# A recurrent RK4 kernel: 36 instead of 40 products a stage, one column block of the second half computed apart, and the cubic in halves in three stages

**Trace summary.** The page is one execution under the profiler, slowest core; times in us unless marked ns, Lnnn a source line. Parts: engine busy times, 40 slices in busy tenths (PEclk is TensorE's granted clock), DMA queues, the critical chain, the costliest instruction groups (busy, mean ns, idle before and its releaser), DMA issues.

```text
span 1565.5 us, 112181 instructions
## 1 busy us (share of the span) xinstructions
PE 1390.2 (89%) x41237; PEld 1261.1 (81%) x41237; DVE 1409.6 (90%) x12441; ACT 1200.3 (77%) x8073; POOL 1170.6 (75%) x3842
## 2 busy tenths in 40 slices
PE   5888998889989899998989898998989998899987
PEld 5887888888888888888878888888888888788886
DVE  6998999899999999999989989999899999899997
ACT  5777777777777777777777777777777777777776
POOL 4777777777777777777777777777777777777775
DMA  1000000000000000000000000000000000000000
GB/s 50 4 18 18 18 18 5 18 18 18 18 6 16 18 18 18 19 4 18 18 18 18 5 18 18 18 18 11 12 18 18 18 18 5 18 18 18 11 6 16
DMA packets 9820, 25.02 MB, mean 16 GB/s; under 512 B 548, under 2 KB 552, under 8 KB 9272
## 3 DMA queue, kind: packets, MB, share of 16 engines
q1 hardware_dynamic: 9272, 17.86, 4.4%
HBM read 9.47 MB, written 8.39 MB: 11 GB/s over the span
## 4 chain that ended last, share of the span: by engine, by line
DVE 64%; ACT 25%; issue 9%; PE 1%; DMA 0%; ACTq 0%; POOL 0%; DVEq 0%
DVE pre L532 16%; ACT t_hilo L333 15%; DVE t_hilo L500 13%; DVE rough L540 10%; DVE tf_ps L518 5%; ACT tf_ps L336 4%; DVE q_raw L550 4%; DVE q_all L495 4%; DVE r_new L536 4%; DVE tf_ps L515 3%; DVE q_ps L550 2%; DVE y_nat L559 2%; ACT hd L321 2%; DVE t_lo_top L500 2%; ACT q_v L328 1%
## 5 line engine op out<-in xcount | busy, mean ns | idle before, releaser
L248 PE MATMUL g_hi<-t_hilo,w_hi 128*128 128x16 f16 x8192 | 499.8, 177 | 151.7 <-ACT t_hilo L333 134.5
L333 ACT ACTIVATE t_hilo<-rough 128x32 f16<-128x32 f32 x2048 | 390.7, 227 | 260.4 <-DVE rough L540 193.1
L248 PEld LDWEIGHTS g_hi<-t_hilo,w_hi 128*128 128x128 f16 x8192 | 377.0, 106 | 264.0 <-ACT t_hilo L333 236.1
L248 PE MATMUL g_ps<-t_hilo,w_lo 128*128 128x16 f16 x8192 | 478.9, 174 | 2.4 <-issue 2.1
L248 PE MATMUL g_ps<-t_hilo,w_hi 128*128 128x32 f16 x8192 | 408.0, 190 | 1.7 <-issue 1.4
L500 DVE CUSTOM_DVE_ANT_1 t_hilo<-tf_ps,t_hilo 128x32 f16<-128x32 f32 x2048 | 307.4, 187 | 100.7 <-ACT tf_ps L336 34.3
L248 PEld LDWEIGHTS g_ps<-t_hilo,w_lo 128*128 128x128 f16 x8192 | 376.9, 104 | 2.8 <-issue 2.0
L248 PE MATMUL g_low<-t_hilo,w_lo 128*128 128x16 f16 x8192 | 369.5, 174 | 1.2 <-issue 1.2
L248 PE MATMUL g_low<-t_hilo,w_hi 128*128 128x16 f16 x8192 | 369.3, 174 | 0.0
L248 PEld LDWEIGHTS g_ps<-t_hilo,w_hi 128*128 128x128 f16 x8192 | 302.7, 106 | 16.8 <-issue 1.5
L248 PEld LDWEIGHTS g_low<-t_hilo,w_lo 128*128 128x128 f16 x8192 | 297.7, 104 | 1.3 <-issue 1.3
(11 more groups left out here) (83 smaller groups left out, 2717.0 us busy)
## 6 DMA issues: line engine op xcount, KB each, us to landing
x_nat<-in_x SPq DMA_DIRECT2D x32, 256.0 KB
out<-y_nat SPq DMA_DIRECT2D x32, 256.0 KB
c_nat<-in_L_cond_coupling SPq DMA_DIRECT2D x1, 1024.0 KB, 5.7
cond_nat<-in_cond SPq DMA_DIRECT2D x1, 32.0 KB, 5.3
bias_nat<-in_L_cond_bias SPq DMA_DIRECT2D x1, 2.0 KB
```

Source lines behind the costliest of these rows:

```text
L248: return pe.matmul(out, w[:, k, j * P:(j + 1) * P], rhs, start=first, stop=False, skip_group_check=True)
L333: act.activation(t_hi(n, h), half(rough, h), ACT.Tanh, scale=one_over_s).then_inc(th_ready[h], 1)
```

**Old kernel.**

- time, median of 3 runs (lowest to highest): 1567.93 us (1567.01 to 1568.15)
- the profiled execution's own time, its span: 1567.62 us, 1565.5 us
- PE busy: 1390.2 us, 89%
- DVE busy: 1409.6 us, 90%
- ACT busy: 1200.3 us, 77%
- POOL busy: 1170.6 us, 75%
- chain that ended last: DVE 64%, ACT 25%, issue 9%, PE 1%
- granted TensorE clock: 1.000

**Reference program.**

```python
def _derivative(q, p, drive, coupling, bias):
    i_couple = jnp.tanh(q) @ coupling.T
    dq = q - q ** 3 / 3.0 - p + drive + i_couple + bias
    dp = EPSILON * (q + ALPHA - BETA * p)
    return (dq, dp)

def _rk4_step(q, p, drive, coupling, bias):
    dq1, dp1 = _derivative(q, p, drive, coupling, bias)
    dq2, dp2 = _derivative(q + 0.5 * DT * dq1, p + 0.5 * DT * dp1, drive, coupling, bias)
    dq3, dp3 = _derivative(q + 0.5 * DT * dq2, p + 0.5 * DT * dp2, drive, coupling, bias)
    dq4, dp4 = _derivative(q + DT * dq3, p + DT * dp3, drive, coupling, bias)
    q_next = q + DT / 6.0 * (dq1 + 2 * dq2 + 2 * dq3 + dq4)
    p_next = p + DT / 6.0 * (dp1 + 2 * dp2 + 2 * dp3 + dp4)
    return (jnp.clip(q_next, -CLAMP, CLAMP), jnp.clip(p_next, -CLAMP, CLAMP))
...
(_, _), q_trace_tbn = jax.lax.scan(scan_fn, (cond, cond), drive_tbn)
return x + jnp.swapaxes(q_trace_tbn, 0, 1)
```

**Change tried.** The second half's two blocks are treated differently. One of them (PAIR) has top and low in one 32-column product with w_hi, as in the first half; the other (LONE) has them separate, its low terms last. Which block is which alternates with the parity of the stage, and so does the bank. The pair's w_hi products come after the first half's, and only then may the second half close. A stage has 36 products for 40. Besides, the cubic is made in halves in stages 0, 1 and 2 (before: in stage 0), q of every stage lies in one SBUF tile (before: in PSUM but for the last stage), its square in PSUM, and ACT reads q for q1_m, q1_c, q2_v and q2_x without waiting for the cubic.

```diff
--- before.py
+++ after.py
@@ -114,11 +114,10 @@
         rough = sb("rough", [P, J, B])[:, :, :]
-        q_raw = sb("q_raw", [P, J, B])[:, :, :]
+        q_at = sb("q_at", [P, J, B])[:, :, :]
         q_init = sb("q_init", [P, J, B])[:, :, :]
...
         t_lo_top = sb("t_lo_top", [P, 2])
-        sq = sb("sq", [P, J, B])[:, :, :]
         pre = sb("pre", [P, J, B])[:, :, :]
...
@@ -126,19 +125,28 @@
 
-        g_ps0, g_hi1, g_low1 = (ps(name)[:, 0:F] for name in ("g_ps0", "g_hi1", "g_low1"))
-        g_ps0 = g_ps0.rearrange("p (j part b) -> p j part b", j=HJ, part=2)
-        g_top = [g_ps0[:, :, 0, :], g_hi1[:, 0:HF].rearrange("p (j b) -> p j b", j=HJ)]
-        g_low = [g_ps0[:, :, 1, :], g_low1[:, 0:HF].rearrange("p (j b) -> p j b", j=HJ)]
-        tf_bank, q_bank = ps("tf_ps", 2), ps("q_ps", 2)
+        g_ps0 = ps("g_ps0")[:, 0:F].rearrange("p (j part b) -> p j part b", j=HJ, part=2)
+        g_even1_low1_odd1 = ps("g_even1_low1_odd1", 3).rearrange("p (bank c) -> p bank c", bank=3)
+        LONE, PAIR = [J - 1, HJ], [HJ, J - 1]
+        g_lone_top, g_lone_low, g_pair, g_top1, g_low1 = [], g_even1_low1_odd1[:, 1, 3 * B:4 * B], [], [], []
+        for odd in range(2):
+            g_bank = g_even1_low1_odd1[:, 2 * odd, :]
+            lone_at = 0 if odd else 4 * B
+            g_lone_top.append(g_bank[:, lone_at:lone_at + B])
+            g_pair.append(g_bank[:, 2 * B:4 * B].rearrange("p (part b) -> p part b", part=2))
+            tops_at = min(lone_at, 2 * B)
+            g_top1.append(g_bank[:, tops_at:tops_at + 4 * B].rearrange("p (j c) -> p j c", j=HJ)[:, :, 0:B])
+            g_low1.append(g_even1_low1_odd1[:, odd:odd + 2, 3 * B:4 * B])
+        tf_bank, sq_bank = ps("tf_ps", 2), ps("sq_ps")
 
...
 
-        tf_ps, a_ps, q_ps = columns(tf_bank, 0), columns(tf_bank, B), columns(q_bank, 0)
+        tf_ps, a_ps = columns(tf_bank, 0), columns(tf_bank, B)
+        sq_ps = sq_bank[:, 0:F].rearrange("p (j b) -> p j b", j=J)
         xy_ps = ps("xy_ps")
         wt_ps = [tf_bank[:, 0:512], tf_bank[:, 512:1024]]
-        setup_ps = q_bank[:, 0:F + J]
+        setup_ps = sq_bank[:, 0:F + J]
         cond_ps = setup_ps[:, 0:F].rearrange("p (j b) -> p j b", j=J)
...
@@ -176,6 +184,15 @@
             return hd[c % 2][:, s, :, :]
+
+        def g_both(n, j):
+            return g_ps0[:, j, :, :] if j < HJ else g_pair[n % 2]
+
+        def g_top(n, h):
+            return g_top1[n % 2] if h else g_ps0[:, :, 0, :]
+
+        def g_low(n, h):
+            return g_low1[n % 2] if h else g_ps0[:, :, 1, :]
 
...
@@ -241,49 +258,54 @@
 
-            def block_of(h, kh):
-                return [(j, k) for j in range(h * HJ, (h + 1) * HJ) for k in range(kh * HJ, (kh + 1) * HJ)]
-
-            def product(out, w, rhs, j, k, first):
+            def product(out, w, rhs, j, k, first=False):
                 return pe.matmul(out, w[:, k, j * P:(j + 1) * P], rhs, start=first, stop=False, skip_group_check=True)
 
-            def low_of_w(n, h, kh):
-                for j, k in block_of(h, kh):
-                    last = product(g_low[h][:, j % HJ, :], w_lo, t_hilo[n % 2][:, k, 0, :], j, k, h == 0 and j == k == 0)
+            def ks(kh):
+                return range(kh * HJ, (kh + 1) * HJ)
+
+            def top_and_low(n, j, kh):
+                for k in ks(kh):
+                    last = product(g_both(n, j), w_hi, t_hilo[n % 2][:, k, :, :], j, k)
                 return last
 
-            def low_of_t(n, h, kh):
-                for j, k in block_of(h, kh):
-                    product(g_low[h][:, j % HJ, :], w_hi, t_hilo[n % 2][:, k, 1, :], j, k, j == HJ and k == 0)
-
-            def top(n, h, kh):
-                for j, k in block_of(h, kh):
-                    last = product(g_top[h][:, j % HJ, :], w_hi, t_hilo[n % 2][:, k, 0, :], j, k, j == HJ and k == 0)
-                return last
-
-            def top_and_low(n, h, kh):
-                for j, k in block_of(h, kh):
-                    last = product(g_ps0[:, j, :, :], w_hi, t_hilo[n % 2][:, k, :, :], j, k, False)
+            def low_of_w(n, j, kh):
+                for k in ks(kh):
+                    product(g_both(n, j)[:, 1, :], w_lo, t_hilo[n % 2][:, k, 0, :], j, k, j == k == 0)
+
+            def lone_top(n, kh):
+                for k in ks(kh):
+                    product(g_lone_top[n % 2], w_hi, t_hilo[n % 2][:, k, 0, :], LONE[n % 2], k, k == 0)
+
+            def lone_low(n):
+                for k in range(J):
+                    product(g_lone_low, w_hi, t_hilo[n % 2][:, k, 1, :], LONE[n % 2], k, k == 0)
+                for k in range(J):
+                    last = product(g_lone_low, w_lo, t_hilo[n % 2][:, k, 0, :], LONE[n % 2], k)
                 return last
...
                 pe.wait_ge(th_ready[0], n + 1)
-                pe.wait_ge(rough_ready[1], 2 * n + 1)
-                top(n, 1, 0)
+                lone_top(n, 0)
+                low_of_w(n, PAIR[n % 2], 0)
                 pe.wait_ge(q_ready[0], n + 1)
-                low_of_w(n, 0, 0)
+                for j in range(HJ):
+                    low_of_w(n, j, 0)
                 pe.wait_ge(th_ready[1], n + 1)
-                top(n, 1, 1).then_inc(closable[1], 1)
-                low_of_w(n, 0, 1)
+                lone_top(n, 1)
+                low_of_w(n, PAIR[n % 2], 1)
+                for j in range(HJ):
+                    low_of_w(n, j, 1)
                 pe.wait_ge(tl_ready[0], n + 1)
-                top_and_low(n, 0, 0)
+                for j in range(HJ):
+                    top_and_low(n, j, 0)
                 pe.wait_ge(tl_ready[1], n + 1)
-                top_and_low(n, 0, 1).then_inc(closable[0], 1)
-                pe.wait_ge(q_ready[1], n + 1)
-                low_of_t(n, 1, 0)
-                low_of_t(n, 1, 1)
-                low_of_w(n, 1, 0)
-                low_of_w(n, 1, 1).then_inc(rough_ready[1], 1)
+                for j in range(HJ):
+                    last = top_and_low(n, j, 1)
+                last.then_inc(closable[0], 1)
+                top_and_low(n, PAIR[n % 2], 0)
+                top_and_low(n, PAIR[n % 2], 1).then_inc(closable[1], 1)
+                lone_low(n).then_inc(rough_ready[1], 1)
 
...
@@ -333,11 +355,11 @@
                     act.wait_ge(q_ready[h], n + 1)
-                    act.activation(half(tf_ps, h), half(q_raw, h) if k == 0 else half(q_ps, h), ACT.Tanh,
+                    act.activation(half(tf_ps, h), half(q_at, h), ACT.Tanh,
                                    scale=one_over_s).then_inc(tf_ready[h], 1)
 
-            def square(dst, src):
-                act.activation(dst, src, ACT.Square, scale=one_over_s).then_inc(sq_ready, 1)
+            def square():
+                act.activation(sq_ps, q_at, ACT.Square, scale=one_over_s).then_inc(sq_ready, 1)
 
...
@@ -346,7 +368,7 @@
                     act.wait_ge(rn_ready, step)
-                square(q_ps, q_raw)
+                square()
                 act.wait_ge(q_clipped, step + 1)
...
@@ -358,27 +380,25 @@
                 tanhs(n + 1, 1)
-                square(sq, q_ps)
-                act.wait_ge(a_ready[1], n + 2)
-                scaled(t["q1_m"], q_ps, TWICE_R2[2]).then_inc(q1_m_ready, 1)
-                scaled(t["q1_c"], q_ps, 1.0).then_inc(q1_c_ready, 1)
+                square()
+                scaled(t["q1_m"], q_at, TWICE_R2[2]).then_inc(q1_m_ready, 1)
+                scaled(t["q1_c"], q_at, 1.0).then_inc(q1_c_ready, 1)
                 if s == 4 and c + 1 < NCH:
...
                 tanhs(n + 2, 2)
-                square(sq, q_ps)
+                square()
                 act.wait_ge(q1_c_ready, step + 1)
...
                 scaled(t["z"], t["eq"], THIRD).then_inc(z_ready, 1)
-                act.wait_ge(a_ready[1], n + 3)
-                scaled(t["q2_v"], q_ps, R_GAIN[3]).then_inc(q2_v_ready, 1)
-                scaled(t["q2_x"], q_ps, Q2_SHARE).then_inc(q2_x_ready, 1)
+                scaled(t["q2_v"], q_at, R_GAIN[3]).then_inc(q2_v_ready, 1)
+                scaled(t["q2_x"], q_at, Q2_SHARE).then_inc(q2_x_ready, 1)
                 if s == 4 and c + 1 < NCH:
...
                 tanhs(n + 3, 3)
-                square(sq, q_ps)
+                square()
                 if s == 4 and c + 1 < NCH:
...
@@ -479,7 +499,7 @@
                                   ALU.mult).then_inc(rough_ready[h], 1)
-                dve.tensor_scalar(half(q_raw, h), half(cond_ps, h), s_up[:, 0:1], None,
+                dve.tensor_scalar(half(q_at, h), half(cond_ps, h), s_up[:, 0:1], None,
                                   ALU.mult).then_inc(q_ready[h], 1)
...
@@ -488,11 +508,11 @@
 
-            HALVED = (0,)
+            HALVED = (0, 1, 2)
 
...
                 dve.wait_ge(q_ready[1], K * step + 1)
-                dve.scalar_tensor_tensor(q0_of(step), q_raw, q_top[:, 0:1], q_least, ALU.min,
+                dve.scalar_tensor_tensor(q0_of(step), q_at, q_top[:, 0:1], q_least, ALU.min,
                                          ALU.max).then_inc(q_clipped, 1)
...
```

(11 more changed lines are left out.)

**After the run.**

| | before | after |
|---|---|---|
| time, median (lowest to highest) | 1567.47 us (1565.78 to 1568.15) | 1539.28 us (1538.84 to 1542.67) |
| profiled execution's span | 1565.5 us | 1540.5 us |

What follows compares the result with a forecast made beforehand. Stages were taken as bound by PE's last product, which holds the second tanh. 256 steps x (0.17 + 0.03) is 51 us, less 5 for hidden gains, giving 1522 us; range 1503 to 1556 us.

Steps and rivals of the forecast that it cites:

- PE's last product holds the second tanh: End of each stage: the next stage's second tanh waits for PE's last product; stage 2's tanh pair takes 0.39 us, not 0.35.
- The shorter PE chain is worth 0.17 us a step, 44 us: Four products fewer end PE 0.11 us sooner; stages 0, 2 and 3 gain about 0.06, 0.06 and 0.05 us.
- Moving q to SBUF and the square to PSUM costs nothing: ACT's and DVE's accesses to q and its square: the swap of places was taken as zero time.
- The halved cubic is worth 8 us, as PE's eight products hold the first close: Stages 1 and 2: pre could start 0.04 us sooner, but PE's eight products limit this; 0.03 us a step kept for both.
- The second close, now behind four more products, stays in step: Second half's close: it waits 0.11 us for four more products, just the distance between the two closes.
- The way to a slower time: Pair's products push second rough and its tanh 0.03 us later in each of 1024 stages: about 1598 us; slower 0.08.

**Why the prediction had the direction and overstated the size.**

The change made 36 products a stage instead of 40, in a new order, made the cubic in halves in two more stages, and moved the state q from PSUM to SBUF and its square from SBUF to PSUM. The main cause of the gain is PE's earlier end, together with the halved cubic. The kernel took 1539.3 us for 1567.5; that it did not reach the forecast 1522 has one main cause, q's move from PSUM to SBUF, which the prediction priced at zero. Built up part by part, the change is: q moved alone, 1567.6 to 1576.6 us (+9.0); then 36 products for 40, to 1556.5 (-20); then the cubic of stages 1 and 2 in halves, to 1539.3 (-17). These shares hold for this order of the parts, as the parts act on each other. Averages below in ns are over the steps in which neither x is read in nor y given out (plain steps), unless whole stages are named.

- **PE's last product holds the second tanh.** Right. A stage begins with the tanhs of the two halves of rough, and the second of them waits for PE's last product of the stage before. Over all steps, the second tanh of stages 2 and 3 started 176 and 159 ns after the first before the change, and 141 and 134 after it; in the plain steps PE's last product ended about 136 and 123 ns after the first tanh before, and 21 and 23 after. In a kernel with the halved cubic and q's place made free of cost (leaving out the transposes and the true values of four copies), 36 products took 1518.7 us and 40 took 1570.1.
- **The shorter PE chain is worth 0.17 us a step, 44 us.** Right only where q's place costs nothing. In that pair of kernels it is worth 51 us, so the size stood there, though shared out otherwise: 50, 23, 67 and 66 ns in stages 0 to 3, where 60, 0, 60 and 50 were forecast. With q moved and the cubic whole it brought 20. The whole change shortened stage 0 by the expected 57 ns, but 27 of these came with q moved alone, because PE then ended in time for the second tanh. Stage 3 gave only 4 of the 50 expected, and of the 39 that stage 2 gave, 28 lay in the cubic.
- **Moving q to SBUF and the square to PSUM costs nothing.** This is the step that failed. With q in PSUM, the two tanhs of q and the square started 79 and 93 ns apart in stage 1; with q in SBUF 119 and 120. The square therefore started at 495 ns for 428 in stage 1, and in stage 3 at 501 for 493 although the first tanh of q came 40 ns sooner; the cubic waits for the square. In the change it starts 32 ns behind the square's listed end and 145 behind the second of DVE's two splits; with q in PSUM in stage 1 it started 46 behind the square and 111 behind the split, which held it there. The square's own move to PSUM did not cost but gave some 15 ns back (from its start to the cubic 237 ns for 252). On the kernel before, the move alone cost 9 us, because there part of it hid behind PE's late end. With 36 products and halved cubic it cost 22 us: without transposes 1540.7 us with q in SBUF, and 1518.7 with q in PSUM and its copies freed. The delays of PE's end and of q's reading lie side by side, and taking one away uncovers the other. The Trainium skill, Perfetto Trace Analysis, section "Optimizing Scalar/DVE Operations", gives ScalarE an access overhead per instruction of about 93 ns for SBUF and 51 for PSUM. The trace agrees in direction: with q in SBUF the starts of the tanhs of q and the square lie 22 to 40 ns further apart.
- **The halved cubic is worth 8 us, as PE's eight products hold the first close.** Too small: with the cubic whole in stages 1 and 2 the change took 1556.5 us, so the halves are worth 17. Pre is the next state without the products, and a close is DVE's adding of them to it. The prediction let PE's products take most of what the halves offer. In the change the first close of stages 1 and 2 came a mean of 226 ns after pre, as with the whole cubic, so DVE's own pace held it. Since pre moved up by 33 ns, the close did too. The room for that came from q's move, which delayed the cubic and not PE's eight products: with the whole cubic these ended 91 ns before the close, for 53 and 66 in stages 1 and 2 before the change. With q in PSUM, free copies and halves PE did hold the close, which then came 241 to 243 ns after pre and 38 after PE's end. From these numbers the halves would be worth at most 15 and 28 ns in stages 1 and 2 with q in PSUM (an estimate), and part of their 17 us made up for q's move.
- **The second close, now behind four more products, stays in step.** Right: it comes 108 ns after the first, as before.
- **The way to a slower time**, pair products pushing the second tanh later, didn't come about; the second tanh comes 136 or 137 ns after the first in every stage of the plain steps.

Putting q back in PSUM as it was would win nothing. With two PSUM banks for q and the copies kept behind the cubic, the kernel without transposes took 1550.2 us, 9.5 more than with q in SBUF: the closes that overwrite q at the start of stages 2 and 3 then wait for the copies and come 0.07 us later. The copies' waits keep DVE's cubic and ACT's copy from reading one bank at once; the Trainium skill, PSUM — Partial Sum Buffer, section "PSUM bank collisions raise a hardware error", asks for a semaphore between two engines on one bank, and no run here tried it without. And with the third bank for the products the change fills all eight: q's two banks are one too many.

What stays open: the worth of 36 products for 40 with q in PSUM and the whole cubic was not measured, so 51 us holds for the halved cubic alone. The halves were not measured alone on the kernel before, and q in a single PSUM bank, with its square in SBUF, was not tried.

**What to carry to other kernels.**

When a change moves a tile between PSUM and SBUF to find room for something else, price each reader that is on the path. The distance from start to start of back-to-back instructions shows the cost; the duration column can hide it (the tanh of q has a mean of 180 ns from either place). Where several chains meet at the end of a stage, shortening one is worth only the distance to the next, and that one must be measured with all parts of the change in it. The worth of one part depends on who holds the stage after the others: the halved cubic brought 17 us with 36 products and q in SBUF, while with 40 products, q in PSUM and its copies freed stages 1 and 2 gave 17 and 16 ns a step and stage 3 took 25 back.

**What was not expected of the hardware.**

- ACT's back-to-back tanhs of 128x32 started 79 to 100 ns apart when they read PSUM and 119 to 122 when they read SBUF, both writing to PSUM, and both are listed with 180 ns. Over all stages the square, reading PSUM and writing SBUF, is listed with 219 ns, and the other way round with 205. Copies of 128x64 to SBUF, 120 ns apart from PSUM, were 146 apart from SBUF; these are also listed as longer, 218 to 223 ns and 240.
- A DVE instruction of 128x128 took a mean of 419 ns with both tensors in SBUF and 342 with one in PSUM. Without the transposes, the steps with this instruction grew by 0.14 and 0.06 us, about what two others saved (0.11 each). As both operands were then one and the same tile, the place of the tensors isn't shown to be the cause.
